# Three context rows per token by indirect DMA instead of one-hot products on TensorE

## The chip, the cores and the metric

The program runs on 8 cores of one Trainium2 chip. Each core does the whole computation for 2 of the 16 sequences of the batch, and no core waits for another. A time is the device time of the slowest core in microseconds. Engines are named as in the profile: PE is TensorE (its weight loads are PEld), DVE is VectorE, ACT is ScalarE, POOL is GpSimd, SP is SyncE, which here issues nearly all DMAs.

## The reference

A token sequence x (256 tokens of 256 features) passes four attention blocks against one context of 120 rows. The change concerns the second, in which every token looks at three neighbouring context rows alone:

```python
q = split(rmsnorm(x_tokens, gamma_q) @ Wq.T)          # 16 heads of 16 features
kn = rmsnorm(ctx, gamma_kv)
k = split(kn @ Wk.T)
v = split(kn @ Wv.T)
mask = (jnp.abs(ctx_pos - ctx_index_per_token[:, :, None]) <= 1)[:, None]
scores = jnp.einsum('bhqd,bhkd->bhqk', q, k) / math.sqrt(hd)
w = jnp.where(mask, jnp.square(jax.nn.relu(scores)), 0.0)
denom = jnp.maximum(w.sum(-1, keepdims=True), EPS_DEN)
out = jnp.einsum('bhqk,bhkd->bhqd', w / denom, v)      # heads joined again
return x_tokens + out @ Wo.T
```

The index of a token is drawn from 0 to 63. The first block is a full cross attention over the context, the third a causal self attention followed by cross attention and a feed-forward part, the fourth a cross attention with heads of 64.

## The kernel before

A core's two sequences are called slot 0 and slot 1. All work of a slot is cut into steps written name.block.number: blocks are 0, 1, S (self attention), C (cross attention), F (feed-forward) and 3. For each slot a hand-written list, ORDER, gives the order of the steps, and a table of counts, TURNS, says for each engine how many steps of slot 0 and slot 1 it takes in turn; so each engine runs one fixed sequence over both slots. A step's data hazards are semaphores: `a_full`/`a_empty` and `d_full`/`d_empty` count the two PSUM buffers of each slot (PA, emptied by ACT; PD, emptied by DVE), `weights_in` the weight loads.

Block 1 in its steps: `kv1` makes keys and values of the 120 context rows (one product of 512 columns), `q1` the queries of the 256 tokens. `hot` (DVE) builds, for j = 0, 1, 2, a 120 x 256 matrix that is one where context row and token index + j - 1 agree; the index row is loaded once to all 120 partitions. ACT writes `kv1` rounded into KVH, DVE the rest into KVL (`kvlow`), and PE fetches for each j the token's key row (step GK) and its value row (step GV) as a product of the one-hot matrix with KVH and KVL:

```python
for t in range(2):
    hot = HOT[s][:, i, t * P:(t + 1) * P]
    ins = product(b[:, t * D:(t + 1) * D], [hot, hot], [KVH[s][:, c:c + D], KVL[s][:, c:c + D]])
```

DVE multiplies a GK result with the query and sums over each head (lines 830 and 832), W turns the sums into weights (837 to 841), GV multiplies (846), GA adds the three terms (851, 852), and `ONT.1.0` (PE, 1195) transposes the result for `OUT.1.0`. POOL computes the inverse roots of the normalizations (`xnorm`, lines 529 to 541) from sums of squares of ACT (735). `ckv`, `v3` and `qkv` are products of other blocks. `product` (line 962) is the helper of nearly all of PE's products; on the profile a product of f32 operands counts twice as many pieces as matmul instructions. Each slot passes data of later blocks through DRAM (`scratch`): `cout`, `sout` write, `cin`, `sin` read back in another shape, all issued by SP in its order.

## Time and profile before

| | us |
|---|---|
| median of 3 runs | 295.42 (293.44 to 297.67) |
| the profiled execution | 295.43 |
| its span on the slowest core (core 3) | 293.7 |
| spans of the eight cores | 287.1 to 293.7 |
| busy: PE, DVE, ACT, POOL | 256.9, 169.3, 146.3, 57.5 |

Times of rows count from the first instruction of the span. Matmuls overlap in the array, so PE's busy time of a group can exceed the time that the group holds the engine. A row of the timeline gives start, duration, engine, line, operation, output and inputs (partitions x elements), the number of merged instructions, and in brackets the engine's idle time ahead of it with what ended it.

### The profile page before, as it was taken

The page shows a single profiled execution, that of the slowest core. Times are in us where ns is not written, and L with a number is a line of the kernel's source. Part 1 is how long each engine was busy: PE and PEld are TensorE (multiplying, and loading weights), DVE is VectorE, ACT ScalarE, POOL GpSimd, SP SyncE. Part 2 cuts the span into 40 slices and gives each one's busy share as a digit, 9 for nine tenths or more (in the row PEclk, how much of TensorE's full clock was granted, in tenths as well). Part 3 has the DMA queues.
Part 4 walks back from the last instruction along what each step waited for, and adds up shares of the span by engine and source line. Part 5 has one row for each costly group of instructions (what it writes and reads, how often), then busy time and mean ns, then how long its engine had stood idle before and what let it go on. Part 6 is the DMA issues. An engine that isn't in the chain of part 4 may idle for free.

```text
span 293.7 us, 4436 instructions; the slowest of 8 cores (287.1 to 293.7 us)
## 1 busy us (share of the span) xinstructions
PE 256.9 (87%) x1632; PEld 183.4 (62%) x1632; DVE 169.3 (58%) x339; ACT 146.3 (50%) x318; POOL 57.5 (20%) x94
## 2 busy tenths in 40 slices
PE   0759998899999999989874889979999999999993
PEld 0645646586756355557552435857898887878682
DVE  4025985449862388877537578722163636998114
ACT  3751798645233348788432469235024406577600
POOL 4220200201000032000404000250023420455603
PEclk9997999999999999999998999979999999999999
DMA  5499800000046558690022272000000000000002
GB/s 130 141 262 312 292 8 2 0 0 3 0 113 86 101 82 111 59 302 3 0 36 38 50 222 88 0 2 0 0 2 1 2 0 1 2 0 0 2 0 71
DMA packets 49967, 18.55 MB, mean 63 GB/s; under 512 B 44122, under 2 KB 48154, under 8 KB 48666
## 3 DMA queue, kind: packets, MB, share of 16 engines
q1 hardware_dynamic: 49226, 17.22, 24.3%
q10 hardware_dynamic: 720, 1.06, 1.5%
q8 instruction: 13, 0.21, 0.3%
q14 instruction: 8, 0.07, 0.1%
HBM read 15.16 MB, written 3.11 MB: 62 GB/s over the span
## 4 chain that ended last, share of the span: by engine, by line
PE 67%; DVE 12%; ACT 9%; issue 4%; POOL 3%; DMA 2%; ACTq 1%; POOLq 0%; SPq 0%; DVEq 0%
PE PA L962 19%; PE PD L962 16%; PE PA L1145 8%; PE PD L1134 4%; PE PD L1121 3%; PE PD L1107 3%; PE PA L1153 3%; DVE XN L922 2%; PE PA L1175 2%; PE PA L1000 2%; ACT PT L722 2%; DVE NM L820 2%; DMA OT<-scratch 2%; DVE X L883 2%; DVE BN L907 2%
## 5 line engine op out<-in xcount | busy, mean ns | idle before, releaser
L820 DVE TENSOR_REDUCE NM<-PD 128x4 f32<-128x480 f32 (+2 forms) x72 | 44.7, 663 | 30.5 <-PE PD L1134 9.7
L705 ACT ACTIVATE PB<-PB 128x480 f32<-128x480 f32 (+1 forms) x68 | 40.2, 613 | 6.5 <-DVE PB L824 6.5
L824 DVE TENSOR_TENSOR PB<-PD,NM 128x480 f32<-128x480 f32 (+1 forms) x68 | 42.0, 660 | 0.0
L1145 PE MATMUL PA<-ID,PB 128*120 128x128 f32 (+1 forms) x272 | 38.1, 278 | 1.6 <-ACT PB L705 1.1
L1145 PEld LDWEIGHTS PA<-ID,PB 128*120 128x120 f32 (+1 forms) x272 | 29.7, 139 | 14.2 <-issue 7.7
L962 PE MATMUL PA<-XT,W 128*128 128x256 f32 x144 | 36.3, 405 | 0.0
L722 ACT ACTIVATE PT<-PA 120x512 f32<-120x512 f32 (+1 forms) x56 | 31.8, 598 | 5.9 <-PE PA L1145 5.7
L962 PEld LDWEIGHTS PA<-XT,W 128*128 128x128 f32 x144 | 28.3, 204 | 6.0 <-issue 1.6
L962 PE MATMUL PD<-W,WIDE 128*128 128x256 f32 x128 | 28.7, 381 | 0.0
L962 PEld LDWEIGHTS PD<-W,WIDE 128*128 128x128 f32 x128 | 23.9, 190 | 4.0 <-issue 0.8
L505 POOL TENSOR_TENSOR VAR<-MV,EPS 128x2 f32<-128x2 f32 (+1 forms) x10 | 2.1, 208 | 103.4 <-DVE MV L909 103.4
L962 PE MATMUL PA<-W,XT 128*128 128x256 f32 (+1 forms) x64 | 20.9, 462 | 1.4 <-ACT XT L631 1.1
L698 ACT ACTIVATE WIDE<-PA 128x512 f32<-128x512 f32 x16 | 9.6, 598 | 18.1 <-PE PA L962 15.9
L563 POOL TENSOR_TENSOR KM<-KS,HM 128x480 f32<-128x480 f32 (+1 forms) x6 | 8.6, 1446 | 44.3 <-ACT KS L645 44.3
L962 PE MATMUL PA<-W,CT 128*120 128x256 f32 (+1 forms) x48 | 17.2, 487 | 0.0
L962 PEld LDWEIGHTS PA<-W,XT 128*128 128x128 f32 x64 | 11.8, 198 | 7.4 <-issue 3.6
L962 PE MATMUL PD<-W,XT 128*128 128x256 f32 x64 | 15.6, 386 | 1.0 <-ACT XT L654 0.7
L571 POOL TENSOR_TENSOR PB<-PB,REC 128x480 f32<-128x480 f32 x12 | 11.6, 986 | 22.9 <-DVE REC L862 22.9
L883 DVE TENSOR_TENSOR X<-PD,X 128x512 f32<-128x512 f32 x8 | 5.5, 692 | 18.2 <-PE PD L962 18.2
L631 ACT ACTIVATE XT<-PA,SHAPE 128x256 f32<-128x256 f32 x12 | 6.1, 561 | 16.9 <-PE PA L1000 16.8
L962 PEld LDWEIGHTS PD<-W,XT 128*128 128x128 f32 x64 | 11.7, 190 | 3.5 <-ACT XT L654 1.1
L1134 PE MATMUL PD<-KM,Q 64*128 64x512 f32 x48 | 13.5, 641 | 0.0
(161 smaller groups left out, 395.4 us busy)
## 6 DMA issues: line engine op xcount, KB each, us to landing
W<-wall SPq DMA_DIRECT2D x9, 1024.0 KB, 15.0
scratch<-WIDE SPq DMA_DIRECT2D x12, 128.0 KB, 2.1
W<-wall ACTq DMA_DIRECT2D x4, 256.0 KB, 8.8
ROW<-rows SPq DMA_DIRECT2D x1, 1024.0 KB, 20.6
OT<-scratch SPq DMA_DIRECT2D x16, 64.0 KB, 2.7
X<-x SPq DMA_DIRECT2D x2, 256.0 KB, 8.8
XN<-scratch SPq DMA_DIRECT2D x8, 64.0 KB, 3.6
scratch<-WIDE SPq DMA_DIRECT2D x2, 256.0 KB, 2.6
```

The lines of the kernel that those rows point to most:

```text
L571: gp.tensor_tensor(p, p, REC[s][:, i % RING, 0, 4 * e:4 * e + 4, None].to_broadcast([P, 4, C]), ALU.mult).then_inc(p_scaled[s], 1)
L698: act.activation(WIDE[s][:, i * 512:(i + 1) * 512], b, ACT.Copy, scale=0.125 if st.name == "q3" else 1.0).then_inc(a_empty[s], 1)
L705: act.activation(p, p, ACT.Exp).then_inc(exp_done[s], 1)
L722: act.activation(dst, b.rearrange("p (h n) -> p h n", h=4), ACT.Copy).then_inc(a_empty[s], 1)
L820: done = own_later(dve.tensor_reduce(NM[s][:, (2 * i + e) % RING, 0:nh], tiles[e], AX.X, ALU.max, negate=True))
L824: dve.tensor_tensor(probs(s, blk, 2 * i + e)[:, 0:nh * n].rearrange("p (h n) -> p h n", h=nh), tiles[e], NM[s][:, (2 * i + e) % RING, 0:nh ...
L883: dve.tensor_tensor(X[s][:, :, :], b, X[s][:, :, :], ALU.add).then_inc(d_empty[s], 1)
L962: ins = pe.matmul(out, lhs[k], rhs[k], start=(k == 0), stop=(k == len(lhs) - 1))
L1107: pe.matmul(tiles[e][:, 0:4 * C], Q[s][rows[e], p, qt * P:(qt + 1) * P], KM[s][rows[e], p, 0:4 * C], start=True, stop=False)
L1121: ins = pe.matmul(tiles[e][:, j * C:(j + 1) * C], WIDE[s][rows[e], m * T + qt * P:m * T + (qt + 1) * P], KT[s][rows[e], p, j, :], start=Tr ...
L1134: pe.matmul(tiles[e].rearrange("p (h n) -> p h n", h=nh), Q[s][rows[e], p, qt * P:(qt + 1) * P], keys_of, start=False, stop=True, skip_gro ...
L1145: ins = pe.transpose(b[0:n, j * P:(j + 1) * P], probs(s, blk, i)[:, j * n:(j + 1) * n], ID[:, :])
```

## The change

`hot`, `kvlow`, KVH, KVL and the 48 one-hot products go. The keys and values of `kv1` are written by SP three times, each shifted by one row, into a table in DRAM whose row holds the three neighbours' keys and values side by side (6 x 256 numbers, 6 KB; 124 rows for each slot, the outer ones zero). POOL fetches, with an indirect DMA for each half of 128 tokens, one such row for each token into the tile PT, which is free at that time. DVE then works on 3 x 256 numbers of a half at once, from SBUF. The table lies in the scratch space of later blocks, so `cout` and `sout` wait for all four gathers. The indices are loaded one to a partition. ORDER and TURNS are replaced throughout. The core of the diff, in the order SP, POOL, ACT, DVE, PE behind the tiles, and at its end the start of slot 1's list:

```diff
-IDX = [w[0:C, 0:T].bitcast(I32) for w in WIDE]
+IDX = two("IDX", [P, 2], I32)
+PROD = [t[:, 1, 0:4, :, :].rearrange("p h a n -> p (h a n)").rearrange("p (t j c) -> p t j c", t=2, j=3) for t in PT]
+KVN = [t[:, 0, :, :, :].rearrange("p h a n -> p (h a n)") for t in PT]
...
         @block.sync
...
-                sp.dma_start(IDX[s][:, :], idx[s:s + 1, :].to_broadcast([C, T])).then_inc(idx_loaded[s], 16)
+                sp.dma_start(IDX[s][:, :], idx[s:s + 1, :].rearrange("a (t p) -> p (a t)", p=P),
+                             allow_slow_non_contiguous=True).then_inc(idx_loaded[s], 16)
...
+            def tables_read(s):
+                for t in range(2):
+                    for k in range(2):
+                        sp.wait_ge(kv_in[k][t], 16)
+            sp.wait_ge(zeros_ready, 1)
+            for s in range(B):
+                for at in (0, (C + 1) * 6 * D):
+                    sp.dma_start(TABLE[s][at:at + 18 * D].rearrange("(p c) -> p c", c=P), ZEROS[:, :])\
+                      .then_inc(zeros_out[s], 16)
+                if st.name == "kvout":
+                    sp.wait_ge(a_empty[s], BANK_NO["kv1", "1", 0, s][0] + 1 + DEPTH)
+                    sp.wait_ge(zeros_out[s], 32)
+                    for j in range(3):
+                        dst = TABLE[s][(3 - j) * 6 * D:(3 - j + C) * 6 * D].rearrange("(r c) -> r c", c=6 * D)
+                        sp.dma_start(dst[:, 2 * D * j:2 * D * (j + 1)], KV1[s]).then_inc(kv_out[s], 16)
...
         @block.gpsimd
...
+                if st.name == "gather":
+                    for t in range(s + 1):
+                        gp.wait_ge(kv_out[t], 48)
+                    gp.wait_ge(rows1_ready[s], 1)
+                    gp.wait_ge(a_full[s], BANK_NO["PV", "0", 0, s][0] + 1)
+                    gp.indirect_dma_start(KVN[s][:, i * 6 * D:(i + 1) * 6 * D], None, ROWS_OF_BOTH.rearrange("(r c) -> r c", c=6 * D)[0:FIRST_ROW[s] + NROWS],
+                                          bass.IndirectOffsetOnAxis(ap=ROW1[s][:, i:i + 1], axis=0)).then_inc(kv_in[i][s], 16)
...
         @block.scalar
...
                 if st.name == "kv1":

                     b = bank(s, a)[0:C, :]
-                    act.wait_ge(hot_ready[s], 1)
-                    act.activation(VA[s][0:C, :, HD], ONEF[0:C, :], ACT.Copy)
-                    act.activation(KV1[s], b, ACT.Copy)
-                    act.activation(KVH[s][:, :], b, ACT.Copy).then_inc(a_empty[s], 1)
+                    act.activation(KV1[s], b, ACT.Copy).then_inc(a_empty[s], 1)
...
         @block.vector
...
                 if st.name == "GK":
-                    b = bank(s, d).rearrange("p (t c) -> p t c", t=2)
-                    dve.tensor_tensor(PROD[s][:, i % 2, :, :], b, Q1[s][:, :, :], ALU.mult).then_inc(d_empty[s], 1)
-                    dve.wait_ge(d_empty[s], d + 1 + DEPTH)
-                    own(dve.tensor_reduce(W1S[s][:, i, :], PROD[s][:, i % 2, :, :].rearrange("p t (h c) -> p (t h) c", h=H),
-                                          AX.X, ALU.add))
+                    dve.wait_ge(kv_in[i][s], 16)
+                    dve.wait_ge(a_empty[s], BANK_NO["q1", "1", 0, s][0] + 1 + DEPTH)
+                    near = KVN[s][:, i * 6 * D:(i + 1) * 6 * D].rearrange("p (j k c) -> p j k c", j=3, k=2)
+                    own(dve.tensor_tensor(PROD[s][:, i, :, :], near[:, :, 0, :], Q1[s][:, i:i + 1, :].to_broadcast([P, 3, D]),
+                                          ALU.mult))
+                    own(dve.tensor_reduce(W1S[s][:, i, :, :].rearrange("p j h -> p (j h)"),
+                                          PROD[s][:, i, :, :].rearrange("p j (h c) -> p (j h) c", h=H), AX.X, ALU.add))
...
         @block.tensor
...
-                if st.name == "GK" or st.name == "GV":
...
-                        ins = product(b[:, t * D:(t + 1) * D], [hot, hot], [KVH[s][:, c:c + D], KVL[s][:, c:c + D]])
...
 ORDER = [
...
-    "cnorm.0.0 cscale.0.0 cT.0.0 masks.0.0 xnorm.0.0 k.0.0 km.0.0 xscale.0.0 xT.0.0 hot.0.0 q.0.0 S.0.0 "
+    "cnorm.0.0 cscale.0.0 cT.0.0 xnorm.0.0 xscale.0.0 masks.0.0 k.0.0 xT.0.0 q.0.0 km.0.0 kv1.1.0 km.0.1 "
```

How the order moves is seen at three places. The first is PE near the start, from q of slot 0 on (buffers end in the slot's number; `XT,W` is q, `KM,Q` with `BIAS` the scores S, `W,CT` of 512 columns kv1, of 256 columns v). Before:

```order
L962 MATMUL PA0<-XT0,W 128x256 x4
L1000 MATMUL PA1<-ID,XN1 128x128 x4
L1107 MATMUL PD0<-KM0,Q0 128x480 x2
L1110 MATMUL PD0<-BIAS0,TOP 128x480 x2
L962 MATMUL PA1<-XT1,W 128x256 x4
L1107 MATMUL PD1<-KM1,Q1 128x480 x2
```

And now:

```order
L996 MATMUL PA0<-XT0,W 128x256 x4
L1034 MATMUL PA1<-ID,XN1 128x128 x4
L1129 MATMUL PD0<-KM0,Q0 128x480 x2
L1132 MATMUL PD0<-BIAS0,TOP 128x480 x2
L996 MATMUL PA1<-XT1,W 128x256 x4
L996 MATMUL PA1<-W,CT1 120x512 x2
L1129 MATMUL PD0<-KM0,Q0 128x480 x2
```

kv1 of slot 1 has moved from block 1 to the place behind slot 1's q, and it waits for the weights of block 1. The second place is PE in block 1, from the transposes of slot 0's normalized tokens (`ID,WIDE0`, xT.1.0) on; `W,XT0` into PA0 is q1, `W,XT1` into PD1 is OUT.0.0 of slot 1, `W,CT` of 256 columns ckv, `ID,XN0` ONT.1.0. Before:

```order
L1000 MATMUL PA0<-ID,WIDE0 128x128 x4
L1195 MATMUL PA1<-ID,XN1 128x128 x4
L962 MATMUL PA0<-W,XT0 128x256 x4
L962 MATMUL PD1<-W,XT1 128x256 x4
L962 MATMUL PD0<-KVH0,HOT0 128x256
L962 MATMUL PD0<-KVL0,HOT0 128x256
```

And now:

```order
L1034 MATMUL PA0<-ID,WIDE0 128x128 x4
L996 MATMUL PD1<-W,XT1 128x256 x4
L996 MATMUL PA0<-W,XT0 128x256 x4
L996 MATMUL PA1<-W,CT1 120x256 x2
L1034 MATMUL PA1<-ID,WIDE1 128x128 x4
L996 MATMUL PA0<-W,CT0 120x256 x2
L996 MATMUL PA1<-W,XT1 128x256 x4
L1217 MATMUL PA0<-ID,XN0 128x128 x4
```

Four steps now stand between slot 0's q1 and its ONT.1.0, and OUT.0.0 of slot 1 stands ahead of q1. The third place is POOL in block 1, from the last `km` of block 0 on; VAR and RSTD belong to outnorm and xnorm, `ROW` to the step shift. Before:

```order
L563 TENSOR_TENSOR KM<-KS,HM 128x480 [waits a_empty1]
L529 TENSOR_TENSOR VAR<-SS,EPS 128x2 [waits square_done0]
L532 TENSOR_TENSOR SS<-VAR,EPS 128x2 [waits var_ready]
L538 TENSOR_TENSOR VAR<-SS 128x2 [waits var_ready,square_done0]
L541 TENSOR_TENSOR RSTD<-VAR,NHALF 128x4 [waits var_ready]
L529 TENSOR_TENSOR VAR<-SS,EPS 128x2 [waits square_done1]
```

And now:

```order
L601 TENSOR_TENSOR KM<-KS,HM 128x480 [waits a_empty1]
L594 DMA PT<-scratch,ROW 128x1536 [waits a_full0,rows1_ready0,kv_out0]
L559 TENSOR_TENSOR VAR<-SS,EPS 128x2 [waits square_done0]
L562 TENSOR_TENSOR SS<-VAR,EPS 128x2 [waits var_ready]
L568 TENSOR_TENSOR VAR<-SS 128x2 [waits var_ready,square_done0]
L571 TENSOR_TENSOR RSTD<-VAR,NHALF 128x4 [waits var_ready]
L594 DMA PT<-scratch,ROW 128x1536 [waits a_full0,rows1_ready0,kv_out0]
L546 TENSOR_TENSOR ROW<-ROW 128x256 [waits rows_in]
L594 DMA PT<-scratch,ROW 128x1536 [waits rows1_ready1,a_full1,kv_out1,kv_out0] x2
L559 TENSOR_TENSOR VAR<-SS,EPS 128x2 [waits square_done1]
```

One gather of slot 0 stands ahead of its outnorm, the other behind its xnorm, and both gathers of slot 1 ahead of slot 1's outnorm.

## Rows read from the trace of the kernel before

**Rows 1.** The page: busy time and share of each engine; the chain by engine.
```profile
PE 256.9 (87%) x1632; PEld 183.4 (62%) x1632; DVE 169.3 (58%) x339; ACT 146.3 (50%) x318; POOL 57.5 (20%) x94
...
PE 67%; DVE 12%; ACT 9%; issue 4%; POOL 3%; DMA 2%; ACTq 1%; POOLq 0%; SPq 0%; DVEq 0%
```
**Rows 2.** Windows: stretch, length, PE PEld DVE ACT POOL busy, PEclk, DMA share, GB/s.
```profile
20.00:40.00 20.00, 17.25 (x90) 10.30 (x90) 15.82 (x31) 10.14 (x23) 1.67 (x2) 0.91 0.80 252
...
62.00:72.00 10.00, 9.39 (x52) 7.42 (x51) 7.84 (x15) 5.95 (x19) 1.59 (x4) 1.00 0.01 2
72.00:84.00 12.00, 11.12 (x60) 8.63 (x59) 10.42 (x20) 2.77 (x6) 0.00 (x0) 1.00 0.13 37
...
97.00:110.00 13.00, 13.00 (x54) 6.46 (x52) 8.57 (x13) 5.66 (x12) 2.66 (x1) 1.00 0.54 96
```
**Rows 3.** The timeline of PE: ONT.1.0 of slot 1.
```profile
87.30 0.60 PE L1195 MATMUL PA<-ID,XN 128*128 128x128 f32 x4
```
**Rows 4.** Groups by line and shape: busy us, mean ns, then idle before and releaser.
```profile
L962 PE MATMUL PD<-KVH,HOT 120*128 120x256 f32 x24 | 7.7, 347 | 0.6 <-DVE XN L846 0.6
...
L962 PE MATMUL PD<-KVL,HOT 120*128 120x256 f32 x24 | 6.1, 281 | 0.0
...
L830 DVE TENSOR_TENSOR WIDE<-PD,WIDE 128x512 f32<-128x512 f32 x6 | 4.1, 687 | 0.5 <-PE PD L962 0.4
...
L802 DVE TENSOR_TENSOR KM<-KS,HM 128x1024 f32<-128x1024 f32 x2 | 2.4, 1224 | 3.6 <-ACT KS L645 3.6
...
L794 DVE TENSOR_SCALAR HOT<-WIDE,KEY 120x256 fp32r<-120x256 int32 x6 | 1.7, 349 | 3.6 <-DMA WIDE<-idx 3.6
```
**Rows 5.** The timeline of PE in block 1: first one-hot product, then ckv.
```profile
63.39 0.47 PE L962 MATMUL PD<-KVH,HOT 120*128 120x256 f32 x1
...
64.53 1.03 PE L962 MATMUL PA<-W,CT 128*120 128x256 f32 x4
```
**Rows 6.** The timeline of PE near the start: S.0.0, then q of slot 1.
```profile
22.07 1.07 PE L1107 MATMUL PD<-KM,Q 64*128 64x480 f32 x4 [2.86 <-issue]
...
23.44 3.47 PE L962 MATMUL PA<-XT,W 128*128 128x256 f32 x8
```
**Rows 7.** The load of block 1's weights (line 393): issue, and time to landing.
```profile
L393 SPq DMA_DIRECT2D W<-wall x1: 413/413/413, 9.5 to 9.5; - x1
...
DMA to landing us min/median/max: 15.0/15.0/15.0
```
**Rows 8.** The timeline of DVE: the first step of W, and the step behind W.
```profile
69.32 0.26 DVE L837 SCALAR_TENSOR_TENSOR W1S<-W1S 128x96 f32<-128x96 f32 x1
...
70.80 0.69 DVE L846 TENSOR_TENSOR XN<-PD,W1S 128x512 f32<-128x512 f32 x1
```
**Rows 9.** The timeline of slot 0 into block 1: OUT.0.0, RSTD, q1.
```profile
51.60 1.97 PE L962 MATMUL PD<-W,XT 128*128 128x256 f32 x8 [0.30 <-issue]
...
56.38 1.02 POOL L541 TENSOR_TENSOR RSTD<-VAR,NHALF 128x4 f32<-128x4 f32 x1
...
60.02 1.99 PE L962 MATMUL PA<-W,XT 128*128 128x256 f32 x8
```
**Rows 10.** The chain that ended last, 185 to 206 us: start, length, what.
```profile
194.99 3.00 PE PA L962 x8
...
202.76 1.73 PE PA L962 x8
```
**Rows 11.** The timeline of SyncE: the SHAPE loads.
```profile
18.47 15.15 SPq L399 DMA_DIRECT2D SHAPE<-rows  x2
```
**Rows 12.** Line 456, stores of 128 rows: duration of the issue, ns min/median/max.
```profile
L456 SPq DMA_DIRECT2D scratch<-WIDE x4: 327/333/1307, 148.3 to 165.5; - x4
```
**Rows 13.** Line 419, the load of 1 MB issued at 170.9 us.
```profile
DMA to landing us min/median/max: 5.1/5.1/5.1
```
**Rows 14.** The timeline of POOL: the two steps km of block S.
```profile
106.72 2.66 POOL L563 TENSOR_TENSOR KM<-KS,HM 128x1024 f32<-128x1024 f32 x1 [37.90 <-ACT KS L645]
...
115.81 1.89 POOL L563 TENSOR_TENSOR KM<-KS,HM 128x1024 f32<-128x1024 f32 x1 [6.43 <-ACT KS L645]
```

More of the change, by code:

```diff
@@ L69 @@
     "ln": (0, 0), "scale": (0, 0), "f1": (1, 0), "f2": (0, 1), "k3": (0, 1), "v3": (1, 0), "q3": (1, 0),
[1 row of a table removed]
+    "residual": (0, 0), "shift": (0, 0), "kv1": (1, 0), "rows1": (0, 0), "kvout": (0, 0), "gather": (0, 0), "q1": (1, 0), "GK": (0, 0), "W": (0, 0),
+    "GV": (0, 0),
     "GA": (0, 0), "PV3": (1, 0), "OUT3": (0, 1), "store": (0, 0), "load": (0, 0),
@@ L200 @@
 BANK_NO = {(x.name, x.block, x.i, x.slot): (x.a, x.d) for s in range(2) for x in STEPS[s]}
-NO_WEIGHTS = ("hot", "residual", "shift", "M", "load", "kvlow", "masks", "cnorm", "cscale", "cT", "xnorm", "xscale", "xT", "km", "S", "E", "N", "T", "PV",
+NO_WEIGHTS = ("rows1", "kvout", "gather", "residual", "shift", "M", "load", "masks", "cnorm", "cscale", "cT", "xnorm", "xscale", "xT", "km", "S", "E", "N", "T", "PV",
               "OTT", "ONT", "PV3", "outnorm", "outscale", "qpT", "kpT", "ckT", "ln", "scale", "cin", "cout", "sin", "sout", "qin",
@@ L286, in build @@
         MV = two("MV", [P, 2, 2])
-        IDX = [w[0:C, 0:T].bitcast(I32) for w in WIDE]
-        W1S = two("W1S", [P, 3, 2 * H])
+        IDX = two("IDX", [P, 2], I32)
+        ROW1 = two("ROW1", [P, 2], I32)
+        ZEROS = sb("ZEROS", [36, P])
+        W1S = two("W1S", [P, 2, 3, H])
         DEN = two("DEN", [P, 2 * H])
@@ L333, in build @@
         gathered = sem2("gathered")
-        kv_split = sem2("kv_split")
+        zeros_out = sem2("zeros_out")
+        kv_out = sem2("kv_out")
+        kv_in = [sem2(f"kv_in{t}") for t in range(2)]
         values_padded = sem("values_padded")
+        zeros_ready = sem("zeros_ready")
         consts_begun = sem("consts_begun")
```

79 lines of the change are left out of this document (35 added, 44 removed), and 91 rows, old and new, of tables (BANKS, ORDER, TURNS).

## The prediction

> **What bounds the kernel now.** I read the page first: TensorE is busy for 87% of the span, and the chain that ended last lies on it for 67% [rows 1]. A busy TensorE is not yet a bound, so the stretches come next [rows 2]: from 97 us to 110 us it has no idle time at all, in the second block (62 to 84 us) it idles 0.61 us and 0.88 us. So time that leaves TensorE before 87 us should stay gone, unless something else takes its place. I use one mark for the sum: the end of ONT.1.0 of slot 1, the transposes of the second block's result, at 87.9 us [rows 3]. From that step to the end the two orders on TensorE hold the same steps with small exchanges, so what is gained or lost at the mark is taken as the change of the whole.
>
> The busy column overstates the part that goes. The 48 one-hot products count 7.7 + 6.1 = 13.8 us [rows 4], but they overlap: eight of them, two steps in a row, hold the place in TensorE's order from 63.39 us to 64.53 us, where the next other product starts [rows 5]. That is 0.57 us for a step; I take 0.6 us, as a step that stands alone has an opening of its own.
>
> **The change, part by part.** *Products off TensorE*: 12 steps (GK and GV, 3 each, 2 slots) by 0.6 us = -7.2 us. The waits around them go too: -0.6 and -0.9 us, the idle time of the two stretches [rows 2].
>
> *The head.* Before, VectorE stood 3.6 us for the broadcast index load ahead of "hot" [rows 4], and the keys' product behind it held S.0.0 of slot 0 until 22.07 us; TensorE waited 2.86 us, and the eight-piece q of slot 1 behind it then took 3.47 us [rows 6] where eight pieces of that size take 1.99 us elsewhere [rows 9]. The granted clock of 20 to 40 us is 0.91, so part of it ran at the lower level, 1.2 GHz [rows 2]. The new order puts "masks" and "km" of slot 0 ahead of any index work, so I take off -2.9 us of wait and -1.5 us of clock. But it also pulls kv1 of slot 1 right behind that q, ahead of S.0.1, and kv1 needs the weights of block 1. Before, kv1 came at 53 us; their load was issued at 9.5 us and landed 15.0 us later, at 24.5 us [rows 7]. TensorE would get there at 19.2 + 1.4 (S.0.0) + 2.0 (q) = 22.5 us: +2.0 us of wait, with every later step of both slots queued behind it, and +1.5 us if the clock falls as it did before. The index load itself turns from a broadcast into 512 pieces of 4 bytes; what that does to the landing behind it on the same queue no row shows. I leave 24.5 us and carry 2 us to either side.
>
> *The new bound in block 1.* Products by row count on VectorE: a step of 512 elements took 0.687 us and one of 1024 took 1.224 us [rows 4], so 768 elements cost 0.687 + 256 x 0.00105 = 0.96 us. For a slot: GK is two multiplies and two reductions, 3.8 us; W stays 1.5 us (69.32 to 70.80) [rows 8]; GV two multiplies, 1.9 us; GA two adds of 512, 1.4 us. That is 8.7 us where the six-piece form needed 6 x 0.69 + 1.5 + 3 x 0.69 + 1.4 = 9.1 us: little is saved on VectorE, and nothing of it can be cut by TensorE any more. From the end of q1 of slot 0 to its ONT.1.0 pass 0.6 (eviction) + 8.7 = 9.3 us. What stands on TensorE between them in the new order is ckv of slot 1 (1.0 us [rows 5]), xT of slot 1 (four transposes, 0.7), ckv of slot 0 and q1 of slot 1 (2.0 [rows 9]): 4.7 us. So TensorE gets a hole of +4.6 us that the old order filled with products and other work, and behind a hole like that it runs slowly: behind the wait for a normalization that ends near 193 us, eight pieces took 3.00 us at 194.99 us and 1.73 us at 202.76 us [rows 10], +1.4 us here. The second slot's 8.7 us run on VectorE while TensorE has OUT, v3, ckv and qkv of slot 0 to do, and cost nothing there.
>
> *Covered parts.* kv1 moves (1.9 us each), it is not added. ScalarE loses two copies of 0.59 us, VectorE the six HOT steps and two KVL steps, all beside busy TensorE; if that cover failed they would only help. Six table writes, four zero writes and four gathers of 768 KB fall into 36 to 80 us, where the first loads are in and the old kernel moves next to nothing; they cannot start earlier, as SyncE is held in the SHAPE issue until 33.6 us [rows 11]. Waits that are added: POOL waits in a gather for the table and for PV.0.0, with outnorm and xnorm of that slot queued behind it; both are ready some 10 us earlier. VectorE waits in GK for a gather, with everything of both slots behind it. SyncE waits in cout and sout for all four gathers, ahead of the q and k round trip; sout of slot 0 is due at about 84 us, the gathers by 70 us. A gather's landing is bounded by a full-megabyte load that was alone in its queue, 5.1 us [rows 13], and its POOL time g from both sides by SyncE's issues, 0.33 us for 128 rows [rows 12] and 15.15 / 2 = 7.6 us for a load of 1024 pieces; no row has a gather. I take 1.3 us, near the ordinary issues. The Trainium skill, page "DMA: Bandwidth & Descriptors", section "Latency and other measured facts", states about 1 us of first-byte latency for this software path; by it g would be about 1 us and the sum the same. The trace holds no such transfer.
>
> *Sum by TensorE's work*: -7.2 - 1.5 - 2.9 - 1.5 + 2.0 + 1.5 + 4.6 + 1.4 = -3.6 us. A second account follows the chain: kv1 of slot 1 ends at 24.5 + 1.9 + 1.5 = 27.9 us where q had ended at 26.9; the same 24.7 us to OUT.0.0 and kv1 of slot 0 put OUT.0.0 at 54.5 us (51.6 before [rows 9]); 10.4 us to the end of q1 as before, 1.9 us for OUT.0.0 of slot 1 that now precedes q1, 9.3 us to ONT, and the 12.6 us of TensorE work from there to the mark (0.6 + 0.6 + 1.9 + 1.4 + 1.9 + 0.7 + 1.0 + 3.9 + 0.6) end at 88.7 us: +0.8 us. It counts every step at its full length and no hole filled, so it is the upper end; I take the middle, -1.4 us. The profiled execution took 295.43 us, 1.7 us more than its span, which is the median of the runs shown (295.42). Forecast: **294.0 us**, no difference that can be told, since about 2% (6 us) is what a measurement of this kernel can tell from no change.
>
> **Rivals.** *A, the work is saved in full*: the block-1 weights land by 22.5 us, the clock keeps its upper level and kv1 fills idle places in block 0. Then only the hole of 4.6 us stands against the -13.1 us of savings: -8.5 us, 286.9 us. For it: TensorE has idle time of its own in block 0 that kv1 could fill (0.7 us of the 2.75 us in 20 to 40 us are not the wait for S.0.0 [rows 2]), and the broadcast index load no longer stands ahead of the weights. Against: two holes of over 2 us, and each such hole before was followed by slow pieces.
>
> *B, POOL's gathers delay slot 1, slower*: in the new order gather 1 of slot 0, the shift (0.73 us) and both gathers of slot 1 stand in a row ahead of outnorm and xnorm of slot 1. Slot 1's squares are due 5.9 us after slot 0's RSTD (0.9 + 0.7 + 1.9 + 0.7 + 1.7), and its query has 3.3 us of slack until VectorE is free of slot 0. So 3g + 0.73 may reach 9.2 us: it decides from g = 2.8 us, and each further us costs 3 us. With g = 5 us it gives 294.0 + 6.6 = 300.6 us, at the bound of 7.6 us 308 us. For it: no POOL row excludes it, and POOL took 1.02 us for a power of 128 x 4 numbers [rows 9]. Against: SyncE's issues of 128 rows are mostly under 1 us.
>
> *C, VectorE holds POOL up*: a POOL step took 2.66 us where one of the same shape took 1.89 us, with a VectorE step of two SBUF operands (km, 1.22 us) beside it [rows 14]. The new GK has two SBUF operands where the old one read PSUM. The Trainium skill, page "SBUF — State Buffer", section "Who interferes with whom", says that such a VectorE instruction contends with a POOL instruction that reads SBUF; the trace agrees with 0.77 us. If each gather of the row is held by two VectorE steps (2 x 1.2 us), g is 3.7 us and the time 294.0 + 2.7 = 296.7 us.
>
> **How the numbers follow.** The forecast, within 3.5 us, has 0.56; A 0.22; B 0.12; C 0.05; exchanges in the order behind the mark that no row prices 0.05, to both sides. Faster by over 2% (under 289.5 us) is most of A and half of the last: 0.21. Slower (over 301.3 us) is the upper part of B and the other half: 0.11. Within 2%: 0.68. The range of 8 in 10 leaves out the lower half of A and the upper half of B: 286.5 to 301 us.
>
> **What would show it.** In the changed profile: S.0.0 of slot 0 near 19.3 us, and a TensorE wait ahead of kv1 near 22 to 25 us; a hole of 4 to 5 us ahead of ONT.1.0 of slot 0 that ends on VectorE's GA; no wait of GK on a transfer; POOL at 1 to 2 us for a gather; ONT.1.0 of slot 1 at 84 to 89 us. Wrong would be: no hole (A), GK waiting for a gather or xnorm of slot 1 late on POOL (B, C), or a difference that arises behind the mark.

## The result, and the profile of the changed kernel

The changed kernel takes 306.44 us (median of four runs, 306.12 to 307.49), the kernel before 294.43 us beside it. The two medians make 1.041; the ratio on record is 1.0475, interval 1.0329 to 1.0622, and takes in a fifth execution, of 309.91 us. The changed kernel is slower by 12 us, and outside the range that was given (286.5 to 301 us). Executions in which any core lay below a mean clock of 0.86 (4 of 140 of the kernel before, 2 of 32 of the changed kernel, one each of e4, e9, e12, e13 and e14) are left out of the counts below, and counted in where a bracket says so.

The page of the changed kernel's slowest core answers to [rows 1]. Behind the busy times stand three rows of 40 slices (tenths of busy time, of the granted TensorE clock, of the DMA engines), the queue of the gathers, and the chain.

```profile
span 304.4 us, 4360 instructions; the slowest of 8 cores (283.1 to 304.4 us)
...
PE 269.9 (89%) x1584; PEld 188.3 (62%) x1584; DVE 165.6 (54%) x330; ACT 145.3 (48%) x316; POOL 61.1 (20%) x96
...
PE   1779998768999999999876879999997999999993
...
PEclk9999999968888888888886788888899999999998
DMA  6699362450266769500022371000000000000001
...
q0 software_dynamic: 576, 3.15, 3.2%
...
PE 72%; DVE 11%; DMA 8%; ACT 3%; SPq 2%; issue 2%; POOL 2%; POOLq 0%; DVEq 0%
```

TensorE holds 48 instructions fewer than before and is busy 13 us longer (256.9 to 269.9 us): it does less, more slowly. The clock row says where. It is full until the second block, drops in the ninth slice, which starts at 61 us, and reads 8 tenths or less in all of the 20 behind it, to 221 us. The first line holds the other half: the spans of the cores lie between 283.1 and 304.4 us. One line per core, span and mean clock:

```profile
core 0: 301.8 us, clock 0.891
core 1: 303.7 us, clock 0.882
...
core 6: 283.1 us, clock 0.978
core 7: 288.5 us, clock 0.978
```

Six cores are slow, by pairs (0 and 1, 2 and 3, 4 and 5); core 6 is faster than every core of the kernel before in its profiled execution (287.1 to 293.7 us). In five executions one to three pairs fell each time, another set every time, 10 of 20 pairs. The time is that of the slowest core, so one pair decides it.

The same stretches on a fallen core (3) and an undisturbed one (6), PE alone: stretch, length, busy us (pieces of work), granted clock, DMA share, GB/s. Core 3:

```profile
53.00:62.00 9.00, 4.97 (x24) 0.95 0.72 233
62.00:72.00 10.00, 8.55 (x29) 0.71 0.16 53
72.00:90.00 18.00, 18.00 (x57) 0.81 0.38 57
160.00:205.00 45.00, 39.09 (x224) 0.77 0.26 62
225.00:280.00 55.00, 52.49 (x374) 1.00 0.01 1
```

Core 6:

```profile
53.00:62.00 9.00, 4.97 (x24) 1.00 0.73 246
62.00:72.00 10.00, 8.50 (x31) 0.83 0.13 41
72.00:90.00 18.00, 17.75 (x65) 1.00 0.50 96
160.00:205.00 45.00, 43.59 (x303) 1.00 0.19 51
```

Until 62 us both do the same work in the same time, though core 3's clock is below full at the end of it (0.95). Then both get a stretch at half speed, 0.50, which pulls the mean of 62 to 72 us down; core 6 returns to 1.00, and core 3 stays at 0.81 until 218.8 us (the 0.77 shown holds another piece at half speed). Behind 225 us both are at 1.00 again; core 3 ends at 304.1 us, core 6 at 283.1.

The timeline of TensorE on core 6 through the second block (start, us, ..., idle time before and what ended it): xT.1.0 of slots 0 and 1, q1 of slot 1, ONT.1.0 and OUT.1.0 of slot 0, and ONT.1.0 of slot 1, which answers to [rows 3].

```profile
54.12 0.66 PE L1034 MATMUL PA<-ID,WIDE 128*128 128x128 f32 x4 [1.48 <-ACT WIDE L779]
...
62.15 0.66 PE L1034 MATMUL PA<-ID,WIDE 128*128 128x128 f32 x4 [3.06 <-ACT WIDE L779]
...
64.31 2.77 PE L996 MATMUL PA<-W,XT 128*128 128x256 f32 x8
67.75 0.66 PE L1217 MATMUL PA<-ID,XN 128*128 128x128 f32 x4 [0.67 <-DVE XN L887]
69.09 1.99 PE L996 MATMUL PD<-W,XT 128*128 128x256 f32 x8 [0.69 <-ACT XT L692]
...
77.81 0.66 PE L1217 MATMUL PA<-ID,XN 128*128 128x128 f32 x4
```

The holes end on ScalarE's normalization (xscale), 1.48 and 3.06 us; the one ahead of ONT.1.0 of slot 0, which I had put at 4.6 us, is 0.67 us. q1 of slot 1 takes 2.77 us where [rows 9] have 1.99, at half speed. On core 3 OUT.1.0 takes 2.39 us for 1.99, a factor of 0.83 in speed, and q1 3.38 us. Core 3 starts ONT.1.0 of slot 1 at 79.51 us, 1.7 us behind core 6; of the 21 us between the two spans, 19 arise after that step:

```profile
64.21 3.38 PE L996 MATMUL PA<-W,XT 128*128 128x256 f32 x8
...
69.42 2.39 PE L996 MATMUL PD<-W,XT 128*128 128x256 f32 x8 [0.69 <-ACT XT L692]
...
79.51 0.70 PE L1217 MATMUL PA<-ID,XN 128*128 128x128 f32 x4
```

The gathers themselves, on POOL of core 6:

```profile
52.90 1.02 POOL L594 DMA_INDIRECT PT<-scratch,ROW  x1 [0.19 <-PE PA L1217]
...
54.86 0.96 POOL L594 DMA_INDIRECT PT<-scratch,ROW  x1 [0.17 <-issue]
56.13 0.95 POOL L594 DMA_INDIRECT PT<-scratch,ROW  x1 [0.31 <-issue]
```

About 1 us each, and GK behind them (58.97 us on VectorE) waits 0.53 us for ScalarE's q1, not for a gather.

### The profile page after: what moved, and what is told of

The parts are those of the page before. It is cut to its first block, busy times and chain, and to the rows that moved or that the text cites. A ratio compares the mean times of both kernels' runs of the same rounds, so it can differ in the third digit from the quotient of the medians.

```text
span 304.4 us, 4360 instructions; the slowest of 8 cores (283.1 to 304.4 us)
## 1 busy us (share of the span) xinstructions
PE 269.9 (89%) x1584; PEld 188.3 (62%) x1584; DVE 165.6 (54%) x330; ACT 145.3 (48%) x316; POOL 61.1 (20%) x96
## 4 chain that ended last, share of the span: by engine, by line
PE 72%; DVE 11%; DMA 8%; ACT 3%; SPq 2%; issue 2%; POOL 2%; POOLq 0%; DVEq 0%
PE PA L996 20%; PE PD L996 16%; PE PA L1167 11%; PE PD L1156 5%; DMA W<-wall 5%; PE PD L1143 3%; PE PA L1175 3%; DMA OT<-scratch 2%; DVE XN L956 2%; PE PA L1197 2%; PE PD L1206 2%; PE PD L1129 2%; PE PD L1137 2%; PE PA L1034 2%; DVE BN L941 2%
## 5 line engine op out<-in xcount | busy, mean ns | idle before, releaser
L1167 PEld LDWEIGHTS PA<-ID,PB 128*120 128x120 f32 (+1 forms) x272 | 32.9, 148 | 17.2 <-ACT PB L740 8.6
L1167 PE MATMUL PA<-ID,PB 128*120 128x128 f32 (+1 forms) x272 | 41.5, 298 | 1.4 <-ACT PT L757 1.4
L996 PE MATMUL PD<-W,WIDE 128*128 128x256 f32 x128 | 30.0, 393 | 0.0
L996 PE MATMUL PA<-W,XT 128*128 128x256 f32 (+1 forms) x64 | 24.3, 525 | 1.1 <-ACT XT L669 1.1
L996 PE MATMUL PA<-W,CT 128*120 128x512 f32 (+1 forms) x48 | 20.2, 553 | 1.7 <-DMA W<-wall 1.7
L996 PEld LDWEIGHTS PA<-W,XT 128*128 128x128 f32 x64 | 14.3, 234 | 7.8 <-issue 4.3
L996 PE MATMUL PD<-W,XT 128*128 128x256 f32 x64 | 17.4, 420 | 1.4 <-ACT XT L692 1.4
L1156 PE MATMUL PD<-KM,Q 64*128 64x512 f32 x48 | 16.1, 753 | 0.0
L996 PEld LDWEIGHTS PD<-W,XT 128*128 128x128 f32 x64 | 12.8, 210 | 4.3 <-ACT XT L692 1.9
L902 DVE TENSOR_SCALAR SUM<-PD 128x16 f32<-128x16 f32 x12 | 2.1, 174 | 23.6 <-PE PD L1206 23.6
```

The costliest lines, as they stand in the source:

```text
L996: ins = pe.matmul(out, lhs[k], rhs[k], start=(k == 0), stop=(k == len(lhs) - 1))
L1156: pe.matmul(tiles[e].rearrange("p (h n) -> p h n", h=nh), Q[s][rows[e], p, qt * P:(qt + 1) * P], keys_of, start=False, stop=True, skip_gro ...
L1167: ins = pe.transpose(b[0:n, j * P:(j + 1) * P], probs(s, blk, i)[:, j * n:(j + 1) * n], ID[:, :])
```

## The experiments

My first theory: TensorE's waits in the second block (4.97 us busy of 9), and the return to full work behind them, bring the fall. The rival: the transfers do, a DMA share of 0.7 where the kernel before has 0.00. The count that decides is pairs of cores at a mean clock below 0.93 (they lie at 0.87 to 0.89, their spans at 300 to 310 us). The kernel before had 4 of 544, in 4 of 136 executions. Where in the span a pair fell is known only for the two profiled executions that caught one, the first and that of c2; of the others the mean is all that is on record. In brackets: the count with the executions that are left out, where it differs; the kernel before then has 12 of 560.

| kernel | pairs fallen | executions with a fall | us, median of those without | ratio to the kernel before, interval |
|---|---|---|---|---|
| changed, first measurement | 10 of 20 | 5 of 5 | none | 1.0475 (1.0329 to 1.0622) |
| changed, c1 | 5 of 24 | 4 of 6 | 292.99 | |
| changed, c2 | 14 of 52 (20 of 60) | 9 of 13 | 292.07 | |
| changed, c3 | 5 of 24 | 4 of 6 | 291.26 | |
| both waits filled, e1 and e5 | 0 of 16, 0 of 48 | 0 of 16 | 294.43 (e5) | 1.0033 (0.9984 to 1.0082) |
| first wait filled, e8 | 0 of 48 | 0 of 12 | 293.54 | 0.9973 (0.9929 to 1.0017) |
| second wait filled, e9 | 4 of 44 (6 of 48) | 3 of 11 | 292.53 | |
| no table, no gathers, e2 | 0 of 40 | 0 of 10 | 291.72 | 0.9948 (0.9904 to 0.9993) |
| table, no gathers, e6 | 0 of 48 | 0 of 12 | 291.20 | 0.9926 (0.9875 to 0.9976) |
| plain reads for gathers, e10 | 3 of 32 | 3 of 8 | 291.19 | |
| other order, e4 and e7 | 0 of 36 (2 of 40), 0 of 48 | 0 of 21 | 292.77 (e7) | 0.9999 (0.9948 to 1.0049) |
| early gathers, e11 | 0 of 48 | 0 of 12 | 292.21 | 0.9923 (0.9880 to 0.9965) |
| early gathers, e13 | 0 of 44 (2 of 48) | 0 of 11 | 291.51 | 0.9967 (0.9931 to 1.0003) |
| early gathers and later reads, e12 | 0 of 44 (2 of 48) | 0 of 11 | 293.25 | 0.9964 (0.9909 to 1.0019) |
| reads ahead, e14 | 2 of 48 (3 of 52) | 2 of 12 | 292.67 | |
| before without products, e3 | 0 of 40 | 0 of 10 | 293.53 | 1.0008 (0.9968 to 1.0048) |

Where executions with a fall and without stand side by side the ratio says nothing about either and is left out. e1 to e4 ran on one chip; c2 and e5 to e7 on another; e8 to e11 on a third; c1, e12 and e13 on a fourth; e14 and c3 on a fifth. No changed kernel ran beside e1 to e4 or beside e8 to e11.

**Filling the waits.** e1 and e5, the same kernel:

```diff
                 if st.name == "xT":
+                    if blk == "1":
+                        b = bank_a(s, a)
+                        for j in range((6, 12)[s]):
+                            pe.matmul(b[:, 0:T], ID[:, :], XT[s][:, j % 2, :], start=True, stop=True)
```

> The changed kernel with products that nobody uses put into TensorE's two longest waits of the second block: 6 of 128x256 ahead of xT.1.0 of slot 0 (a wait of 1.48 us) and 12 ahead of xT.1.0 of slot 1 (a wait of 3.06 us). They write the bank that the transposes behind them write over; the output does not change. First theory (the waits): the granted clock falls on pairs of cores because TensorE stands in the second block (4.97 us busy of 9 us from 53 to 62 us) and is then asked for everything at once; with the waits filled the granted clock of 72 to 90 us is 1.00 on all cores, all spans are 283 to 291 us, and the time is 286 to 293 us. Second theory (the transfers): the table's writes and the gathers (a DMA share of 0.7 from 54 to 64 us, where the kernel before has 0.00) bring the fall; filling the waits changes nothing, pairs of cores stay at 0.81 from 72 to 205 us, and the time is 305 to 309 us.

> The fill of TensorE's waits of 1.48 and 3.06 us once more, beside the control. First theory (the fall needs TensorE to stand and start again): no pair falls, spans of 284 to 292 us, a time of 291 to 296 us. Second theory (the gathers' transfers alone bring it): pairs fall as often as in the control, and executions with a fall take 304 to 308 us.

No fall in 64 pairs, where the control beside e5 (c2) had 14 of 52. With TensorE's unused work in the waits the clock holds, so the waits are needed for the fall. By itself the version is no gain (294 to 296 us, where e1 was expected at 286 to 293): the filled time is still lost.

**Taking the gathers away.** e2 drops the table too, e6 keeps it:

```diff
-                    gp.indirect_dma_start(KVN[s][:, i * 6 * D:(i + 1) * 6 * D], None, ROWS_OF_BOTH.rearrange("(r c) -> r c", c=6 * D)[0:FIRST_ROW[s] + NROWS],
-                                          bass.IndirectOffsetOnAxis(ap=ROW1[s][:, i:i + 1], axis=0)).then_inc(kv_in[i][s], 16)
+                    gp.memset(KVN[s][:, i * 6 * D:(i + 1) * 6 * D], 0.5).then_inc(kv_in[i][s], 16)
```

> The changed kernel without the writes into the table and without the gathers: a memset of POOL to 0.5 stands in each gather's place, so the second block works on constants and the output is not the reference's. The order of all steps stays. First theory (the waits): TensorE stands as long in the second block, the fall to 0.81 from 72 us on stays on pairs of cores, and the time is 303 to 308 us. Second theory (the transfers): without them the clock of 72 to 90 us is 1.00 on all cores and the time is 285 to 292 us. A third (the price of the gathers themselves, on POOL or in waits for their landing) would show as an end of ONT.1.0 of slot 1 that comes 1 us or more earlier on cores whose clock does not fall; the other two expect less than 0.5 us there.

> The changed kernel with the table written as before, but each gather replaced by a memset of POOL to 0.5 (the second block works on constants, so the output is not the reference's). TensorE's waits of 1.48 and 3.06 us stay. First theory with the waits alone: pairs fall as often as in the control, to 304 to 308 us. Second theory, and the third by which the waits and the gathers that land beside them are both needed: no pair falls, and the time is 290 to 294 us, with the half-speed stretch behind the wait of 3.06 us still there on most cores.

No fall in 88 pairs, with the same waits. Two windows of e6, core 0 (PE alone): TensorE resumes and stands as in the changed kernel, the DMA engines do nothing.

```profile
54.00:56.00 2.00, 1.91 (x11) 1.00 0.00 0
...
60.00:62.00 2.00, 0.00 (x0) 1.00 0.00 0
```

What TensorE multiplies up to the fall is the same data in both; the constants reach it only with ONT.1.0. So the table's writes alone do not bring the fall, and the reads are needed. Neither of my theories stands: each names a cause that does nothing without the other. The third rival that e2 was to show, a price of the gathers themselves at ONT.1.0 of slot 1, is not shown: the median start of that step over the eight cores is 77.7 us in e2, 79.0 in c1 and 77.9 in c3, and the cores of e2 alone differ by 4.6 us.

**The kernel before without its products.**

```diff
...
-                    for t in range(2):
-                        hot = HOT[s][:, i, t * P:(t + 1) * P]
-                        ins = product(b[:, t * D:(t + 1) * D], [hot, hot], [KVH[s][:, c:c + D], KVL[s][:, c:c + D]])
-                    ins.then_inc(d_full[s], 1)
+                    pe.sem_inc(d_full[s], 1)
```

> The kernel before with its 12 steps GK and GV taken off TensorE (they only signal) and VectorE working on Q1 in place of the products' banks, so the output is not the reference's. No table, no gather, the order of before. First theory (the waits): with 7.2 us of products gone the waits of the second block that they filled are open, TensorE is busy under 80% from 53 to 72 us, the granted clock falls to 0.81 on pairs of cores, and the time is 300 to 307 us although work was only taken away. Second theory (the transfers): no fall, 285 to 289 us.

Both theories missed. No fall, which fits a fall that needs the transfers, but no gain either: 1.0008 (0.9968 to 1.0048). With the products gone TensorE stood where they had been (busy 7.54 of the 10 us from 62 us on, on core 0, against 9.16 before), and ran part of that stretch at half speed (a mean clock of 0.83, against 1.00). The products had mostly filled waits that were there anyway, and kept the clock up meanwhile.

**Another order of the same steps.** OUT.0.0 of slot 1 ahead of xT.1.0 of slot 0, ckv of slot 1 ahead of q1 of slot 0, ckv.C.1 of slot 0 ahead of xT.1.0 of slot 1, by TensorE's table of turns (the new table stands on one long line; here is its piece in place of the old second line):

```diff
-        2, 3, 1, 5, 4, 1, 8, 3, 2, 7, 3, 1, 1, 1, 4, 1, 3, 3, 7, 1, 3, 3, 5, 8, 7, 5, 1, 1, 6, 3, 2, 2, 3, 4, 1, 3,
+        1, 3, 1, 4, 5, 2, 8, 3, 2, 7, 3, 1, 1, 1, 4, 1, 3, 3, 7, 1, 3, 3, 5, 8, 7, 5, 1, 1, 6, 3, 2, 2, 3, 4, 1, 3,
```

> The changed kernel with four steps of TensorE in another order in the second block: OUT.0.0 of slot 1 ahead of xT.1.0 of slot 0, ckv.C.0 of slot 1 ahead of q1.1.0 of slot 0, and ckv.C.1 of slot 0 ahead of xT.1.0 of slot 1. The work is the same. The waits of 1.48 and 3.06 us should shrink to some 0.7 and 1.2 us. First theory (the waits): fewer cores fall, or none, and the time is 284 to 296 us; were the smaller waits enough for a fall, 303 to 306 us. Second theory (the transfers): the fall stays on pairs of cores, 303 to 307 us.

> The other order of four TensorE steps once more, beside the control. The wait of some 3.1 us ahead of xT.1.0 of slot 1 is still there in it, and so are the gathers; gone are the 1.48 us ahead of xT.1.0 of slot 0, and TensorE is busy 6.1 to 6.6 us of the 9 from 53 to 62 us instead of 5. If that is enough to keep the clock, no pair falls and the time is 291 to 295 us; if the absence of falls on the other chip was that chip's, pairs fall as often as in the control, with 304 to 308 us.

No fall in 84 pairs. This was the result that moved me: in e7 the later wait is as long as ever, and the clock holds. (The line says who waits for whom, then us in total, times, longest.)

```profile
PE PA L1030 <- ACT WIDE L775: 3.1, 1, 3.1
```

What is gone is the wait of 1.48 us ahead of xT.1.0 of slot 0 (0.69 us are left ahead of OUT.0.0). That points to the short wait, where I had looked at the long one.

**The control.**

> The changed kernel itself once more, on the chip of the experiments, beside the kernel before. All three edits of it and the kernel before without its products came out between 291 and 296 us there, none with pairs of cores at 0.81 from 72 to 205 us, so this run says what they are to be held against. If the fall belongs to the changed kernel (the waits and the transfers together, each needed, since the fill took away the one and the memsets the other), it is here again: pairs of cores at a mean clock of 0.88 to 0.89 with spans of 300 to 308 us, a time of 305 to 308 us. If the fall belongs to the first measurement and not to the kernel, the spans are 283 to 291 us at 0.97 to 0.98 and the time is 289 to 293 us, a ratio to the kernel before of 0.985 to 0.995; then the fill (295.6 us) and the other order (293.7 us) were no gain but a loss of some 2 to 4 us.

> The changed kernel unchanged, on one chip with the three runs that follow, since the edits so far ran on another chip than the repeat of it. In the two measurements so far 10 of 20 and 5 of 24 pairs of cores fell to a mean clock of 0.88 to 0.89 with spans of 300 to 308 us. If that is the kernel's own, at least 4 of 24 pairs fall here too, in at least half of the executions, and those take 304 to 308 us, the others 291 to 294 us. If it hangs on the chip, no pair falls and the time is 291 to 294 us.

> The changed kernel unchanged, the control on the same chip: in the measurements so far 29 of 96 pairs fell, in 18 of 24 executions; at least 8 of 48 here, executions with a fall 303 to 309 us, the others 291 to 294 us.

The fall is the kernel's: with the first measurement 34 of 120 pairs, on every chip that it was asked on. c1 was meant for the chip of e1 to e4 and ran on another, so what those four are held against comes from other chips; e5 to e7 repeat three of them beside c2. Here is the moment on a fallen core, core 2 of c2, by the microsecond and then behind it:

```profile
55.00:56.00 1.00, 1.00 (x7) 1.00 0.49 98
56.00:57.00 1.00, 1.00 (x7) 1.00 1.04 362
...
60.00:61.00 1.00, 0.00 (x0) 1.00 1.07 369
61.00:62.00 1.00, 0.00 (x0) 0.86 0.96 252
62.00:63.00 1.00, 0.00 (x0) 0.81 1.04 283
...
72.00:90.00 18.00, 18.00 (x57) 0.81 0.36 56
```

TensorE stands from 53.5 to 55 us; then it and the gathers come up together, and for five microseconds both are nearly full. On this core the clock changes after 61 us, while TensorE stands again, which made the 3.06 us look guilty. The traces alone do not decide it: on core 0 of the first profile the clock falls at 60.0 us, half a microsecond ahead of that core's long wait, but its partner, core 1, was in its own by then (from 59.6 us of its time, with the fall at 59.8). The next two runs fill one wait each.

**One wait at a time.** The fill of e1 with (6, 0) and with (0, 12) products:

> The changed kernel with unused products in the first of the two waits only: 6 of 128x256 ahead of xT.1.0 of slot 0 (1.48 us, ahead of the three gathers that land close together). The wait of 3.06 us, in which the fall to 0.81 begins while the gathers hold the DMA engines at a share of 0.9 to 1.1, stays open. If TensorE must stand while the gathers land, that is untouched and pairs fall as in the control (20 of 60), to 304 to 308 us. If it is the two waits one behind the other that count (as the other order says, which kept the wait of 3.1 us and lost the falls), no pair falls: 291 to 295 us.

> The changed kernel with unused products in the second wait only: 12 of 128x256 ahead of xT.1.0 of slot 1 (3.06 us), the wait of 1.48 us left open. If TensorE must stand while the gathers land, no pair falls and the half-speed stretch behind the wait is gone: 290 to 295 us. If a short stand ahead of the gathers is enough, pairs fall as in the control: 304 to 308 us.

The first wait filled: no fall in 48 pairs. The second filled: 4 of 44. The wait that each leaves, e8 and then e9 (for what, total, times, longest; the fill ahead of it hides what ended it):

```profile
PE PA L1038 <- issue: 3.1, 1, 3.1
```

```profile
PE PA L1038 <- issue: 1.5, 1, 1.5
```

So the short wait, whose end meets the gathers, is the one that counts. The fill is longer than that wait (2.76 us in e8) and moves the steps behind it by some 0.9 us as well; e7, which shortens the wait without a fill, points the same way. e9 falls more rarely than the kernel without the fill did on other chips (34 of 120), so the long wait may add to it; without a control beside e9 that is not shown.

**Bytes or gathers.**

```diff
...
-                                          bass.IndirectOffsetOnAxis(ap=ROW1[s][:, i:i + 1], axis=0)).then_inc(kv_in[i][s], 16)
+                    gp.dma_start(KVN[s][:, i * 6 * D:(i + 1) * 6 * D],
+                                 ROWS_OF_BOTH.rearrange("(r c) -> r c", c=6 * D)[60 * s + 30 * i:60 * s + 30 * i + P]).then_inc(kv_in[i][s], 16)
```

> The changed kernel with each gather replaced by a plain read of 128 rows that lie one behind the other in the table, of the same size, from the same place in POOL's order (for slot 0 it also waits for slot 1's table); the second block works on the wrong rows, so the output is not the reference's. If it is the 0.79 MB a time that land while TensorE stands, pairs fall as in the control, to 303 to 308 us. If it is the gathers as such (rows by an address each, POOL writing their descriptors), no pair falls and the time is 289 to 293 us.

3 of 32 pairs: plain reads of the same size do it too; whether more rarely, 32 pairs without a control beside them cannot tell.

**Gathers out of the way.** In the order of each slot, ahead of the norms; the tables of turns follow (POOL's is shown, those of ScalarE, VectorE and TensorE change too):

```diff
-    "T.0.7 PV.0.1 OTT.0.1 ONT.0.0 OUT.0.0 outnorm.0.0 xnorm.1.0 xscale.1.0 outscale.0.0 gather.1.1 "
+    "S.0.3 kvout.1.0 E.0.4 E.0.5 T.0.4 M.0.3 v.0.0 PV.0.0 gather.1.0 gather.1.1 E.0.6 T.0.5 OTT.0.0 E.0.7 T.0.6 "
...
-    "OTT.0.1 ONT.0.0 gather.1.0 gather.1.1 OUT.0.0 outnorm.0.0 xnorm.1.0 xscale.1.0 ckv.C.0 xT.1.0 q1.1.0 "
+    "M.0.2 E.0.4 E.0.5 T.0.3 S.0.3 T.0.4 M.0.3 E.0.6 E.0.7 T.0.5 PV.0.0 gather.1.0 gather.1.1 T.0.6 T.0.7 OTT.0.0 PV.0.1 "
...
-        1, 1, 6, 11, 46, 37, 38, 42, 36, 38, 5, 36, 52, 10, 2, 2, 12, 9, 13, 12, 6, 22, 12, 10, 2, 4,
+        1, 1, 6, 11, 40, 28, 6, 9, 38, 42, 36, 38, 5, 36, 52, 10, 2, 2, 12, 9, 13, 12, 6, 22, 12, 10, 2, 4,
```

> The changed kernel with its four gathers issued as soon as the tile that they write is free, behind PV.0.0 of their slot, ahead of all the norms on POOL: they should land by some 52 us, while TensorE is still busy, and the DMA share of 55 to 62 us falls from 0.9 to near 0. TensorE's two waits stay. If the fall needs gathers that land while TensorE stands, no pair falls: spans of 282 to 290 us and a time of 290 to 293 us, a ratio to the kernel before of 0.985 to 0.998, the best of all variants. If the gathers bring the fall wherever they lie, or the waits are enough by themselves, pairs fall: 303 to 308 us.

> The kernel with early gathers once more, beside the one above and on the same chip: no pair falls, 290 to 293 us, a ratio to the kernel before of 0.988 to 0.997. A single pair at 0.88 to 0.89 with spans over 300 us in it would say that early gathers only make the fall rarer.

No fall in 92 pairs, TensorE's waits untouched. Core 0 of e11, PE alone: the transfers are over when TensorE takes up work again at 54 us.

```profile
48.00:52.00 4.00, 3.08 (x29) 1.00 0.92 321
52.00:54.00 2.00, 0.52 (x5) 1.00 0.34 138
54.00:56.00 2.00, 2.00 (x12) 1.00 0.00 0
```

The expectation of e13 says what would make the fall only rarer: a single pair at 0.88 to 0.89 with spans over 300 us. The execution of e13 that is left out holds one (cores 6 and 7, 306.9 and 312.3 us), beside a pair at 0.82. With it e11 and e13 have 2 of 96 pairs where the kernel before has 12 of 560 and the changed kernel 40 of 128: the fall is about as rare as in the kernel before, and not shown to be gone.

Faster than the kernel before by 0.8% (0.9880 to 0.9965) in one measurement, by 0.3% in the other, whose interval reaches 1.0003. It is the version to keep, with a gain of 1 to 2 us, less than the 2% that counts as a difference here.

**Is the coincidence enough?** e12 puts three reads back into the early version, at the old places; e14 adds reads ahead of the wait to the changed kernel.

```diff
...
+                    gp.dma_start(SPARE[0][:, :], wall[:, 0:6 * D]).then_inc(spare_in[0], 16)
                     gp.wait_ge(rows_in, 16)
                     gp.tensor_tensor(row("b2"), row("b2"), row("b_ff2"), ALU.add).then_inc(var_ready, 1)
+                    gp.dma_start(SPARE[1][:, :], wall[:, 6 * D:12 * D]).then_inc(spare_in[1], 16)
+                    gp.wait_ge(spare_in[0], 16)
+                    gp.dma_start(SPARE[0][:, :], wall[:, 12 * D:18 * D]).then_inc(spare_in[0], 16)
```

```diff
                 if st.name == "cout":
+                    if s == 0:
+                        sp.wait_ge(a_full[1], BANK_NO["PV", "0", 1, 1][0] + 1)
+                        for n in range(2):
+                            sp.dma_start(SPARE[n][:, :], wall[:, n * 6 * D:(n + 1) * 6 * D]).then_inc(spare_in, 16)
```

> The kernel with early gathers (no fall in 48 pairs), and three plain reads that nobody needs put back where the changed kernel had its last three gathers in POOL's order: 768 KB each, out of the weights in DRAM into two spare tiles (the third waits until the first has landed). All the work of the second block stays as in the early version, the waits of 1.48 and 3.06 us too. Theory now: the fall comes where TensorE takes up work behind the 1.48 us wait while transfers of this size set in; then the falls are back, in some 5 to 20 of 48 pairs, and executions with one take 303 to 308 us. Rival: what the early version changed was the gathers' own order or VectorE's data, not the transfers beside the restart; then no pair falls and the time is 290 to 293 us.

> The changed kernel with its gathers where they were, and two plain reads of 768 KB each out of the weights into spare tiles that nobody uses, issued by SP when PV.0.1 of slot 1 is done (near 49 us), so that the DMA engines are already busy while TensorE stands for 1.48 us and takes up work again; the gathers follow in the same places. Only traffic is added. If the fall hangs on TensorE and the transfers both rising from nothing at once (the version with early gathers and later reads had transfers running through the stand and no fall in 44 pairs), no pair falls and the time is 291 to 294 us, faster than the changed kernel by 12 us with more to move. If what matters is only that gathers land beside TensorE's work after the stand, pairs fall as in the control, to 303 to 308 us.

e12 went against the theory: no fall in 44 pairs. But it did not keep all else as it was. Its windows (core 4) differ from those of c2: the DMA engines are at work before and during the stand, and the third read comes late.

```profile
53.00:54.00 1.00, 0.01 (x1) 1.00 0.69 178
...
56.00:57.00 1.00, 1.00 (x7) 1.00 1.00 393
60.00:61.00 1.00, 0.00 (x0) 1.00 0.12 49
```

And POOL, which waits for the first read ahead of the third, starts slot 1's normalization later. TensorE's second wait, which was to stay at 3.06 us, is 4.7 us on this core (of two waits for the same line, 6.2 us in total) and 3.7 to 5.5 us on seven of the eight:

```profile
PE PA L1032 <- ACT WIDE L777: 6.2, 2, 4.7
```

So e12 does not say by which of these changes the fall stayed away. The guess was that TensorE and the transfers must both rise from nothing, and e14 was to try it; it fell too: 2 of 48 pairs, against 5 of 24 in the control. In its profiled execution, which had no fall, the DMA share within the stand of 1.48 us is 0.92 to 1.03 on all eight cores, where the changed kernel's first profile has 0.00 on all eight. Traffic ahead makes the fall rarer at most. So two conditions are shown to be needed for falls as frequent as the changed kernel's, each by taking it away: the wait of 1.48 us, and the reads that land behind it. What else must come together stays open.

## Why the prediction was wrong

By its own list of what would show it, with an undisturbed core where the fall does not enter:

- *Head, -2.9 - 1.5 + 2.0 + 1.5.* S.0.0 of slot 0 came at 17.4 us on core 6 (forecast 19.3), and kv1 of slot 1 waited for its weights on a few cores only, up to 1.7 us. The larger slip is the base: the 2.86 us of [rows 6] belong to the slowest core of that execution alone; the other seven waited 0.65 us or less. The same step on core 0 of the kernel before, and the mark there:

```profile
18.66 1.08 PE L1107 MATMUL PD<-KM,Q 64*128 64x480 f32 x4 [0.64 <-issue]
...
82.25 0.60 PE L1195 MATMUL PA<-ID,XN 128*128 128x128 f32 x4
```

and on core 0 of the changed kernel in c1, whose profiled execution had no fall:

```profile
17.66 1.07 PE L1129 MATMUL PD<-KM,Q 64*128 64x480 f32 x4 [0.25 <-ACT Q L677]
...
78.08 0.66 PE L1217 MATMUL PA<-ID,XN 128*128 128x128 f32 x4
```

The head as a whole was put at -0.9 us, and S.0.0 on core 0 came 1.0 us earlier (18.66 to 17.66). That is luck: there the wait of 2.86 us had not been, and kv1 did not wait.
- *Products and waits, -7.2 - 1.5.* e3 shows what the products alone are worth: no time that can be told (0.9968 to 1.0048), since they lay in waits that stay, and part of the freed stretch then ran at half speed.
- *Hole of 4.6 us on VectorE's GA.* The chain was sized well: from the start of GK at 58.97 us to the end of GA at 67.69 us are 8.7 us on core 6, and ONT.1.0 of slot 0 does end its wait on GA. But that wait is 0.67 us. Most of the hole, 3.06 us, came earlier, ahead of xT.1.0 of slot 1, which waits for its normalization. The 1.48 us ahead of xT.1.0 of slot 0 lie before q1 and stood in no term.
- *Half speed behind the hole, +1.4 us.* It is there: ckv and q1 of slot 1 took 1.88 and 2.77 us on core 6 for 1.03 and 1.99. But ONT.1.0 did not come later by it: on core 0 of e6 both ran at full speed, TensorE then waited 2.05 us for GA, and ONT.1.0 started at 67.72 us, against 67.75 us here. The sum counted this time twice.
- *Gathers.* 0.95 to 1.2 us of POOL each (1.3 taken), no wait of GK for one: rivals B and C did not happen. Neither did A, though kv1 mostly found its weights: of the savings that A kept, the head's 2.9 us of wait and 1.5 us of clock were one core's alone (from 18 to 30 us the others ran at 1.00), and the 8.7 us of products and waits were not to be had (e3). The sentence of the Trainium skill that I had set beside the price (page "DMA: Bandwidth & Descriptors", section "Latency and other measured facts", about 1 us) agrees with these rows as far as they show POOL's part. The gathers landed a median of 5.8 to 7.8 us after their issue, by core, so the 5.1 us of [rows 13] were no bound; nothing waited for it.
- *The mark.* Forecast 84 to 89 us for the core of [rows 3], 3.6 us earlier by TensorE's work. Core 0 gained 4.2 us (82.25 to 78.08), and its span 6.1 us (289.3 to 283.2), but one core is not the whole: over the eight cores the median mark went from 82.3 to 79.0 us in c1 and 77.9 us in c3, the median span from 287.9 to 286.1 and 284.2 us. Over all executions and cores without a fall the median span went from 288.6 to 286.1 us beside c1, and executions without a fall take 291.3 to 293.0 us (the medians of c1 to c3). So far the forecast of 294.0 us would have stood.

The step that failed is the one that carried the mark to the end: "what is gained or lost at the mark is taken as the change of the whole". It assumes that the same work costs the same behind the mark. On a fallen pair it does not: 0.81 from 59.4 to 218.8 us, 304.1 us where 283.1 stood without it. Of these 21 us that no term of the sum held, 1.7 are there at the mark and the rest arise behind it; 22 of 30 executions had such a pair. The list did name "a difference that arises behind the mark" as what would be wrong, but gave it 0.05, to both sides. I had weighed the gathers' traffic only as a delay ("where the first loads are in and the old kernel moves next to nothing"), and a stand of TensorE only as lost time and a short stretch at half speed. The two together were in no rival. Some of the prediction's own sums are off by about 0.1 us, too little to matter: 19.2 + 1.4 + 2.0 is 22.6, VectorE's four parts make 8.6, and the two rows behind the 1.4 us differ by 1.3.

## What to carry to other kernels

Work that is taken off a busy engine may have been filling its waits: ask what stands there afterwards, and what else starts in that moment. Where a large transfer can be issued while TensorE is still busy, or a small wait ahead of it be filled, try that before giving the change up: here three gathers, issued earlier from the same queue, were worth some 13 us (median 304.67 us in c1, 291.52 us in e13, on one chip). And compare core by core, since one pair of cores decides the time, and the slowest core of one execution is a poor base for a sum.
